# Rewriting the hand-written order of the items on each engine of a two-layer transformer kernel

## The chip, the cores and the metric

The kernel runs on one core of one Trainium2 chip. The metric is the device time of one execution in microseconds (us). The median of three runs of the kernel before is 270.03 us (269.78 to 270.17).

## What is computed

Six stages follow each other, each with a residual sum and a layer norm over 128 features. There are 8 sequences of 128 rows.

```python
x = _layernorm(x + _L0_attn_ref(x, ...))      # 16 heads of 8, causal softmax attention
x = _layernorm(x + _L0_xattn_ref(x, ctx_1024, ctx_1024, fside, mask, ...))  # masked softmax, weights times fside
x = _layernorm(x + _L0_ffn_ref(x, ...))       # router, top 2 of 8 low-rank experts
x = _layernorm(x + _L1_attn_ref(x, ...))      # projection, 40-tap memory filter, projection
x = _layernorm(x + _L1_xattn_ref(x, ctx_1024, ctx_1024, ...))  # retention: decayed scores, group norm, silu gate
x = _layernorm(x + _L1_ffn_ref(x, ...))       # silu(a)*b, two 512x512 gelu layers, projection
```

## The kernel before

Everything stays on the chip: the weights are loaded once, eight sequences of 128 rows are kept in one buffer, and all engines work on different stages at once. The norms are numbered 0 to 5 in the order of the stages; from stage 2 on the work goes by pairs of sequences, j = 0 to 3.

The two softmax attentions and the retention share one pipeline. Its unit is a quad: one sequence of one of the three cores (A0, A1, RET), in the order of `QUADS`; quads 0 to 15 are softmax, 16 to 23 retention. A softmax quad n has four units i of four heads each:

- `M.n.i` and `S.n` on TensorE (L954, L957, L974): mask and scores into five score banks of PSUM
- `max.n.i` on VectorE (L696), `exp.n.i` on ScalarE (L583, four activations)
- `T.n.i` on TensorE (L983): transposes of the probabilities; `copy.n.i` on VectorE (L708, L711) brings them to SBUF
- `PV.n` (L993): the values. `recip.n`, `rT.n`, `outT.n`, `y.n` normalise, project and add to the residual; `rstd.m.j` and `apply.m.j` on GpSimd are norm m of pair j (L543, and L550 for the normalised rows), `xb.m.j` adds the next bias (L560)

A retention quad has `S.n`, `decay.n.i` (L718), `PV.n`, `grab.n`, `square.j`, `spread.j` and `retY.j`. Beside these stand the projections (`firstK`, `firstQ`, `projK`, `projQ0`, `projV`, `projK4`, `projQ1`, `projQ4`), the experts (`route`, `gate`, `gatedT`, `experts`), the memory filter (`projP`, `dft`, `idft`, `memY`; `freqW` makes its weights), `xT.m.j` (transposed rows for the next stage, L1072) and the last stage, `ff.j.layer.m` (L1171 for layer 0, L1179 for layers 1 and 2) and `ffY.j` (L1189).

What sets the order is the table `ORDER`: a list of items for each engine, worked through from left to right. Each engine waits in that order on counted semaphores; nothing is reordered at run time. Up to `PV.23` all products other than the scores go round three PSUM banks, given out in the order of TensorE's list, so a product also waits until its bank's last content has been taken. Five score banks tie `M` and the retention's `S` to earlier `exp` and `decay` items in the same way. The DMAs are issued by SyncE in an order that is not in the table, apart from the four output stores.

Of the kernel before, what the change touches and what calls it, by code (L numbers as in the profile page):

```python
# [13 lines left out]
B, S, D = 8, 128, 128  # L14
# [38 lines left out]
def slot_of(g, i):  # L53
# [96 lines left out]
def make_programs():  # L150

    return {engine: [(kind, *map(int, numbers)) for kind, *numbers in (item.split(".") for item in line.split())]
            for engine, line in ORDER.items()}
# [4 lines left out]
                 projP=1, memY=1, projQ4=2, silu=1, spread=1, retY=1, ffY=1, dft=1, idft=1, freqW=1, ff=1)  # L158
# [1144 lines left out]
```

## Time and profile before

| what | value |
|---|---|
| median of three runs | 270.03 us (269.78 to 270.17) |
| the profiled execution's own time | 270.19 us |
| its span, first to last instruction | 268.4 us |
| TensorE busy | 246.8 us (92%) |
| VectorE busy | 194.1 us (72%) |
| ScalarE busy | 161.0 us (60%) |
| GpSimd busy | 86.3 us (32%) |
| HBM | 8.30 MB read, 0.52 MB written |

The shares are averages over a kernel whose stages have different limits; the table by stretches in the rows below is to be read before them. A busy TensorE is one with a matmul in its pipeline, and need not be one that starts matmuls as fast as it can. A wait is put down to what ended last.

### The profile page before, as it was taken

How to read it: one execution, taken by the hardware profiler on the slowest of the kernel's cores; microseconds unless marked ns; L12 is line 12 of the kernel's file. 1: busy time of each engine (PE TensorE's matmuls, PEld its weight loads, DVE VectorE, ACT ScalarE, POOL GpSimd, SP SyncE). 2: the span in 40 equal slices, each digit the busy share in tenths (PEclk: the TensorE clock that was granted, in tenths of full speed). 3: DMA queues.
4: the chain of work that ended last, by engine and by line, in shares of the span. 5: the costliest groups of instructions: out<-in, count | busy, mean ns of one | idle time of the engine just before them, and what ended most of it. 6: DMA issues, size and time to landing. Idle time of an engine off the chain costs nothing. (4 is left out here: it accounts for less than half of the span.)

```text
span 268.4 us, 6267 instructions
## 1 busy us (share of the span) xinstructions
PE 246.8 (92%) x2069; PEld 179.7 (67%) x2069; DVE 194.1 (72%) x518; ACT 161.0 (60%) x654; POOL 86.3 (32%) x182
## 2 busy tenths in 40 slices
PE   8889999999999999999787768999999999999990
PEld 4445666757665776575474545767789788888990
DVE  2788999999999999999999999975684720020213
ACT  4799888889899767988711151354246724184120
POOL 0260024106145713353826564245303110000124
PEclk9999999999999999999999999999999999999998
DMA  6992000000000071000000000000000000000011
GB/s 157 374 302 96 2 1 4 0 2 2 4 2 0 4 266 50 0 4 0 2 1 2 0 2 1 1 2 0 2 2 1 0 2 0 0 0 2 1 39 39
DMA packets 4382, 9.22 MB, mean 34 GB/s; under 512 B 728, under 2 KB 2815, under 8 KB 4223
## 3 DMA queue, kind: packets, MB, share of 16 engines
q1 hardware_dynamic: 4350, 8.83, 9.6%
q8 instruction: 17, 0.28, 0.4%
q14 instruction: 15, 0.11, 0.2%
HBM read 8.30 MB, written 0.52 MB: 33 GB/s over the span
## 5 line engine op out<-in xcount | busy, mean ns | idle before, releaser
L583 ACT ACTIVATE probs<-ps,nmax 128x128 f32<-128x128 f32 x256 | 91.1, 399 | 10.9 <-DVE nmax L696 10.7
L583 ACT ACTIVATION_READ_ACCUMULATOR probs<-ps,nmax 128x1 f32 x256 | 60.3, 238 | 0.0
L1179 PE MATMUL ps<-hid,wh 128*128 128x256 f32 x256 | 57.0, 380 | 0.1
L543 POOL TENSOR_TENSOR rstd<-vpe,mhalf 128x2 f32<-128x2 f32 x24 | 16.8, 702 | 115.0 <-DVE vpe L817 115.0
L1179 PEld LDWEIGHTS ps<-hid,wh 128*128 128x128 f32 x256 | 48.1, 190 | 7.6 <-issue 1.2
L696 DVE TENSOR_REDUCE nmax<-ps 128x4 f32<-128x512 f32 x64 | 41.9, 679 | 3.7 <-PE ps L974 3.5
L983 PE MATMUL ps<-ident,probs 128*128 128x128 f32 x256 | 37.1, 277 | 0.4
L983 PEld LDWEIGHTS ps<-ident,probs 128*128 128x128 f32 x256 | 29.2, 141 | 10.6 <-issue 4.0
L674 ACT ACTIVATE hid<-ps,cols 128x256 f32<-128x256 f32 x32 | 13.2, 472 | 29.4 <-PE ps L1179 29.3
L974 PE MATMUL ps<-bd,statT 32*128 32x512 f32 x192 | 27.4, 639 | 1.2 <-DVE weightsT L718 0.7
L993 PE MATMUL ps<-weightsT,vpad 128*32 128x128 f32 x768 | 25.1, 275 | 0.6 <-DVE weightsT L711 0.5
L914 DVE SCALAR_TENSOR_TENSOR hid<-ps,cols,gateA 128x256 f32<-128x256 f32 x16 | 7.5, 481 | 24.6 <-PE ps L1171 14.2
L993 PEld LDWEIGHTS ps<-weightsT,vpad 128*32 128x32 f32 x768 | 19.8, 109 | 6.9 <-issue 3.5
L550 POOL TENSOR_SCALAR X<-Z,nmean,rstd 128x128 f32<-128x128 f32 x48 | 22.3, 474 | 1.4
L718 DVE TENSOR_TENSOR weightsT<-ps,causalT 128x512 f32<-128x512 f32 x32 | 20.6, 678 | 2.0 <-PE ps L974 2.0
L708 DVE COPY weightsT<-ps 128x512 f32<-128x512 f32 x32 | 21.0, 681 | 1.1 <-PE ps L983 0.9
L711 DVE TENSOR_TENSOR weightsT<-ps,gT 128x512 f32<-128x512 f32 x32 | 21.0, 675 | 0.9 <-PE ps L983 0.8
L560 POOL TENSOR_TENSOR XB<-X,rows 128x256 f32<-128x256 f32 x20 | 14.7, 747 | 9.9 <-DMA X<-in_X 9.9
L1171 PE MATMUL ps<-statT,wi 128*128 128x256 f32 x64 | 15.1, 382 | 0.0
L919 DVE TENSOR_TENSOR ysc<-ps,rows 128x256 f32<-128x256 f32 x4 | 1.7, 421 | 17.8 <-PE ps L1189 17.8
L538 POOL COPY rexp<-recip 128x128 f32<-128x128 f32 x16 | 4.7, 293 | 29.9 <-DVE recip L797 29.9
L669 ACT ACTIVATE gateA<-ps,cols 128x256 f32<-128x256 f32 x16 | 7.3, 473 | 11.1 <-PE ps L1171 10.2
(140 smaller groups left out, 397.8 us busy)
## 6 DMA issues: line engine op xcount, KB each, us to landing
wh<-in_wh SPq DMA_DIRECT2D x1, 2048.0 KB, 7.7
rows<-in_rows SPq DMA_DIRECT2D x1, 576.0 KB, 5.2
X<-in_X SPq DMA_DIRECT2D x1, 512.0 KB, 5.7
ctxT<-in_ctxT SPq DMA_DIRECT2D x1, 512.0 KB, 6.5
wh<-in_maskI SPq DMA_DIRECT2D x1, 512.0 KB, 7.4
gT<-in_gT SPq DMA_DIRECT2D x1, 512.0 KB, 8.0
wi<-in_wi SPq DMA_DIRECT2D x1, 512.0 KB, 6.6
out<-X SPq DMA_DIRECT2D x4, 128.0 KB, 1.7
```

What stands on the lines that cost most here:

```text
L543: pool.tensor_tensor(rstd[:, m, 2 * j:2 * j + 2], vpe[:, m, 2 * j:2 * j + 2], mhalf[:, :].broadcast_to([128, 2]), ALU.pow).then_inc(rstd_r ...
L550: last = pool.tensor_scalar(X[:, b, :], Z[:, b, :], nmean[:, m, b:b + 1], rstd[:, m, b:b + 1], ALU.add, ALU.mult)
L583: last = act.activation(p, scores_ps(n, i)[:, S * h:S * (h + 1)], ACT.Exp, bias=nmax[:, u % (2 * GROUPS), h:h + 1], accum_out=rowsum[:, n ...
L696: dve.tensor_reduce(nmax[:, u % (2 * GROUPS), :], scores_ps(n, i).rearrange("p (h k) -> p h k", h=HG), AX.X, ALU.max, negate=True).then_in ...
L708: dve.tensor_copy(weightsT[:, u % RING, :, :], src).then_inc(wT, 1)
L711: dve.tensor_tensor(weightsT[:, u % RING, :, :], src, bcast(gT[:, b, :], HG), ALU.mult).then_inc(wT, 1)
L718: dve.tensor_tensor(weightsT[:, u % RING, :, :], scores_ps(n, i).rearrange("p (h q) -> p h q", h=HG), bcast(causalT[:, :], HG), ALU.mult). ...
L974: pe.matmul(scores_ps(n, i), statT[p, core, S * b:S * (b + 1)], bd[p, b, :, :].rearrange("p h s -> p (h s)"), start=core == RET, stop=True ...
L983: last = pe.transpose(bank[:, S * h:S * (h + 1)], probs[:, u % PROBS, S * h:S * (h + 1)], ident[:, :])
L993: last = pe.matmul(bank[COLG * i:COLG * (i + 1), 0:S], vpad[:, n % 2, slot_of(g, i), :], weightsT[:, unit_no(n, g) % RING, i, :], start=(g ...
L1171: last = pe.matmul(bank[:, 2 * S * i:2 * S * (i + 1)], wi[:, i, 128 * m:128 * (m + 1)], x5T[:, j, :], start=True, stop=True)
L1179: last = pe.matmul(bank[:, 2 * S * half:2 * S * (half + 1)], wh[:, layer - 1, c, o:o + 128], hid[layer - 1][:, j % 2, c, :], start=(c == 0 ...
```

## The change

`ORDER` is written anew for TensorE, ScalarE, VectorE and GpSimd. The items, their instructions, the waits and buffers of each are the same; only their order on the engine differs, and with TensorE's order the round of PSUM banks. The lists came out of a plan with a duration for each item; in the new plan `apply`, the normalised rows, has the duration that was measured in place of a shorter one. That duration itself stands nowhere in the kernel. The number of activation table loads that the order asks for goes from 17 to 15. One line more is in the file, so line numbers behind the table are higher by one.

```diff
     "PE": (
-        "firstK.0 firstQ.0 M.0.0 firstK.1 M.0.1 firstK.2 M.0.2 M.0.3 S.0 M.1.0 projV.0.0 projK.0.1 M.1.1 projQ0 T.0.0 "
...
+        "firstK.0 firstK.1 M.0.0 firstQ.0 firstK.2 firstK.3 M.0.1 M.0.2 M.0.3 S.0 M.1.0 projV.0.0 T.0.0 M.1.1 "
...
     "ACT": (
-        "firstQ.0 firstK.1 exp.0.0 exp.0.1 projK.0.1 exp.0.2 projQ0 exp.0.3 projK.1.0 exp.1.0 exp.1.1 exp.1.2 "
...
+        "firstK.1 firstQ.0 firstK.3 exp.0.0 exp.0.1 exp.0.2 exp.0.3 projK.0.1 firstQ.1 exp.1.0 exp.1.1 exp.1.2 projQ0 "
...
     "POOL": (
-        "apply.2.3 bd.2.2 rstd.4.0 xb.2.3 apply.4.0 rstd.3.3 apply.3.3 square.1 bd.2.3 vpad.20 xb.3.1 xb.3.2 xb.3.3 "
...
+        "apply.3.2 rstd.2.3 apply.2.3 bd.2.2 rstd.4.0 apply.4.0 xb.2.3 square.1 vpad.20 vpad.21 rstd.3.3 apply.3.3 "
```

**ScalarE at the start.** The kernel before: `bd` is `firstK` (four activations each), `statT` of 256 columns `firstQ`, of 512 `projQ0`, `wh` is `projK`, `probs` the exponentials, four for each unit.

```order
L610 ACTIVATE statT<-ps,bqs 128x256
L604 ACTIVATE bd<-ps,bkh,cols 128x128 x4
L583 ACTIVATE probs,rowsum<-ps,nmax 128x128 x8
L597 ACTIVATE wh<-ps,cols 128x512
L583 ACTIVATE probs,rowsum<-ps,nmax 128x128 x4
L615 ACTIVATE statT<-ps,bqs 128x512
L583 ACTIVATE probs,rowsum<-ps,nmax 128x128 x4
L597 ACTIVATE wh<-ps,cols 128x512
L583 ACTIVATE probs,rowsum<-ps,nmax 128x128 x12
L610 ACTIVATE statT<-ps,bqs 128x256
L604 ACTIVATE bd<-ps,bkh,cols 128x128 x4
```

The same place in the changed kernel, to the end of quad 1:

```order
L605 ACTIVATE bd<-ps,bkh,cols 128x128 x4
L611 ACTIVATE statT<-ps,bqs 128x256
L605 ACTIVATE bd<-ps,bkh,cols 128x128 x4
L584 ACTIVATE probs,rowsum<-ps,nmax 128x128 x16
L598 ACTIVATE wh<-ps,cols 128x512
L611 ACTIVATE statT<-ps,bqs 128x256
L584 ACTIVATE probs,rowsum<-ps,nmax 128x128 x12
L616 ACTIVATE statT<-ps,bqs 128x512
L584 ACTIVATE probs,rowsum<-ps,nmax 128x128 x4
```

The second `firstK` group (sequence 3) has moved from behind the seventh unit of exponentials to ahead of the first, and the projections stand behind the four units of quad 0 and between those of quad 1.

**GpSimd where the last stage begins.** Before; `X` from `Z` is `apply`, `rstd` its root, `XB` is `xb`, `cs` is `square`, `bd` the retention's keys:

```order
L508 TENSOR_SCALAR bd<-statT,cols 128x2x128 x4
L543 TENSOR_TENSOR rstd<-vpe,mhalf 128x2
L560 TENSOR_TENSOR XB<-X,rows 128x256
L550 TENSOR_SCALAR X<-Z,nmean,rstd 128x128 x2
L543 TENSOR_TENSOR rstd<-vpe,mhalf 128x2
```

Now:

```order
L509 TENSOR_SCALAR bd<-statT,cols 128x2x128 x4
L544 TENSOR_TENSOR rstd<-vpe,mhalf 128x2
L551 TENSOR_SCALAR X<-Z,nmean,rstd 128x128 x2
L561 TENSOR_TENSOR XB<-X,rows 128x256
L568 TENSOR_TENSOR cs<-cen,vals 128x256
```

`xb.2.3` has moved behind `apply.4.0`, for which `xT.4.0` and with it the last stage's first product wait.

**TensorE at the same place.** Before, from `PV.18`; `wvc` is `projV.2.1`, `ident,X` is `xT.4.0`, `inv,spec` is `idft.3`:

```order
L993 MATMUL ps<-weightsT,vpad 32x128 x16
L974 MATMUL ps<-bd,statT 128x512 x4
L1034 MATMUL ps<-wvc,ctxT 128x128 x4
L1072 MATMUL ps<-ident,X 128x128 x2
L1131 MATMUL ps<-inv,spec 128x128 x4
L1171 MATMUL ps<-statT,wi 128x256 x2
```

Now, from `S.20`:

```order
L975 MATMUL ps<-bd,statT 128x512 x4
L994 MATMUL ps<-weightsT,vpad 32x128 x16
L1073 MATMUL ps<-ident,X 128x128 x2
L1132 MATMUL ps<-inv,spec 128x128 x4
L1172 MATMUL ps<-statT,wi 128x256 x2
L1140 MATMUL ps<-wf,mem 128x128 x2
```

`PV.19` has come ahead of `xT.4.0`, and `projV.2.1` has gone to an earlier place, behind `projP.2`. On VectorE two items more stand ahead of `rstd.4.0` than before: `decay.19.3` and the copy of `projV.2.1`.

## Rows read from the trace of the kernel before

**Rows 1.** Windows: length, each engine's busy us (instructions), clock, DMA.

```profile
13.00:37.48 24.48, 22.63 (x193) 13.11 (x197) 21.36 (x42) 23.42 (x123) 5.97 (x13) 1.00 0.34 118
37.48:121.00 83.52, 82.10 (x834) 56.07 (x826) 79.83 (x213) 71.23 (x379) 31.74 (x71) 1.00 0.08 27
121.00:169.49 48.49, 38.31 (x397) 26.08 (x396) 46.28 (x139) 18.75 (x63) 26.90 (x52) 1.00 0.01 1
169.49:262.50 93.01, 92.43 (x614) 78.26 (x614) 38.33 (x102) 39.93 (x70) 16.60 (x32) 1.00 0.01 4
```

**Rows 2.** Waits of VectorE, 37.6 to 171 us: total, times, longest.

```profile
DVE nmax L696 <- PE ps L974: 0.8, 4, 0.2
...
DVE outT L805 <- issue: 0.2, 1, 0.2
```

**Rows 3.** Waits of TensorE from 171 us on.

```profile
PE ps L1072 <- POOL X L550: 0.3, 1, 0.3
```

**Rows 4.** Timeline of ScalarE: start, length, instruction, idle time before it.

```profile
5.71 0.47 ACT L610 ACTIVATE statT<-ps,bqs 128x256 f32<-128x256 f32 x1 [2.65 <-PE ps L1020]
6.51 1.50 ACT L604 ACTIVATE bd<-ps,bkh,cols 128x128 f32<-128x128 f32 x4 [0.33 <-PE ps L1018]
9.65 0.37 ACT L583 ACTIVATE probs<-ps,nmax 128x128 f32<-128x128 f32 x1 [1.63 <-DVE nmax L696]
...
21.41 1.64 ACT L604 ACTIVATE bd<-ps,bkh,cols 128x128 f32<-128x128 f32 x4
22.78 0.53 ACT L583 ACTIVATE probs<-ps,nmax 128x128 f32<-128x128 f32 x1
```

**Rows 5.** Timeline of VectorE: the first maxima of quads 1 to 4.

```profile
16.19 1.29 DVE L696 TENSOR_REDUCE nmax<-ps 128x4 f32<-128x512 f32 x2 [0.88 <-PE ps L974]
...
23.05 1.29 DVE L696 TENSOR_REDUCE nmax<-ps 128x4 f32<-128x512 f32 x2 [1.06 <-PE ps L974]
...
30.79 1.89 DVE L696 TENSOR_REDUCE nmax<-ps 128x4 f32<-128x512 f32 x3 [0.52 <-PE ps L974]
...
37.48 0.69 DVE L696 TENSOR_REDUCE nmax<-ps 128x4 f32<-128x512 f32 x1 [0.20 <-PE ps L974]
```

**Rows 6.** The load of `wr`: when it was issued, and its time to landing.

```profile
L469 SPq DMA_DIRECT2D wr<-in_wr x1: 576/576/576, 7.7 to 7.7; - x1
...
DMA to landing us min/median/max: 8.5/8.5/8.5
```

**Rows 7.** Timelines from quad 8's first maximum to quad 9's: VectorE, ScalarE.

```profile
65.56 1.29 DVE L696 TENSOR_REDUCE nmax<-ps 128x4 f32<-128x512 f32 x2 [0.18 <-PE ps L974]
...
69.29 0.69 DVE L711 TENSOR_TENSOR weightsT<-ps,gT 128x512 f32<-128x512 f32 x1 [0.35 <-PE ps L983]
...
72.70 0.69 DVE L696 TENSOR_REDUCE nmax<-ps 128x4 f32<-128x512 f32 x1
...
69.04 0.60 ACT L642 COPY wfreq<-ps 85x512 f32<-85x512 f32 x1
```

**Rows 8.** Timelines where the last stage begins: VectorE, GpSimd, TensorE.

```profile
167.78 0.80 DVE L867 TENSOR_TENSOR spec<-prod 85x512 f32<-85x512 f32 x1
169.90 1.87 DVE L718 TENSOR_TENSOR weightsT<-ps,causalT 128x512 f32<-128x512 f32 x3
...
159.95 0.88 POOL L550 TENSOR_SCALAR X<-Z,nmean,rstd 128x128 f32<-128x128 f32 x2
166.65 0.70 POOL L543 TENSOR_TENSOR rstd<-vpe,mhalf 128x2 f32<-128x2 f32 x1 [1.53 <-DVE vpe L817]
167.31 0.73 POOL L560 TENSOR_TENSOR XB<-X,rows 128x256 f32<-128x256 f32 x1
168.03 1.31 POOL L550 TENSOR_SCALAR X<-Z,nmean,rstd 128x128 f32<-128x128 f32 x2
...
165.85 1.08 PE L993 MATMUL ps<-weightsT,vpad 128*32 128x128 f32 x32
...
169.49 0.41 PE L1072 MATMUL ps<-ident,X 128*128 128x128 f32 x2 [0.40 <-POOL X L550]
```

133 rows, old and new, of the table ORDER are left out of this document.

## Prediction

> **What bounds the kernel now.** The work of every engine is the same after the change, so I read first the windows, to see who limits which stretch [rows 1]. From 37.48 to 169.49 us VectorE is busy 79.83 of 83.52 and 46.28 of 48.49 us. What it waits there for others comes in six kinds, 2.7 us in all, the first and the last of which are shown [rows 2]; the other 3.2 us of its idle time are gaps inside items, which an order can't remove. TensorE is busy 82.10 of 83.52 us in the first of these windows, but only 38.31 of 48.49 in the second. From 169.49 to 262.50 it is busy 92.43 of 93.01 us, and from 171 us on it waits for another engine once, 0.3 us [rows 3]. So the kernel has a head that ends when VectorE has done what the last stage needs, at `xT.4.0` (169.49, [rows 8]), and a tail of 93 us that is TensorE's own. Behind that 5.9 us follow (to the end of the span, 268.4): the last norm and store, which have the same items as before. The time can change in four ways: VectorE idle less in the first 37 us, idle more or less to 169, reach `xT.4.0` with less or more work behind it, or TensorE idle in the tail.
>
> **The start.** In the timeline of VectorE the first maximum of each of the quads 1 to 4 starts after a wait of 0.88, 1.06, 0.52 and 0.20 us for its scores [rows 5]. The scores wait for masks, masks for score banks, and these for exponentials: ScalarE is late. It is idle 1.63 us ahead of its first exponential, and then puts `firstK.3` in among the exponentials of quad 1, where it takes from 21.41 to 22.78, 1.37 us [rows 4]. The change does `firstK.3` ahead of the first exponential, in that idle time (1.64 us of work into 1.63). What it costs: one more product of TensorE stands ahead of `S.0`, and `firstQ.0` is second on ScalarE, behind 1.50 us of `firstK.1`, whose product comes earlier by `firstQ.0`'s. Following the items, `firstK.1` on ScalarE would run from 5.2 to 6.75, `firstQ.0` to 7.2, and `S.0` starts some 0.3 us later than before. That leaves 1.37 - 0.3 = 1.07 us at least. At most it is the whole idle time, 1.63, plus the 0.20 left in front of quad 4. The other moves here (`projV.0.1` early on VectorE, `projQ0` and `projK.1.0` behind the exponentials of their quad) fill waits of VectorE, so I take 1.3, nearer to the lower end. One thing has no margin: `projK4.0` now stands ahead of `T.0.2`, and needs `wr`, which lands at 7.7 + 8.5 = 16.2 us [rows 6]. By the same walk its turn comes at 16.4, so it just does not wait. Behind it would wait `T.0.2`, `T.0.3`, the masks of quad 2 and `S.2`.
>
> **The middle.** A quad can't be shorter than its loop: maximum, three units of exponentials, mask, scores, next maximum. From quad 8's first maximum to quad 9's it took 72.70 - 65.56 = 7.14 us, with one copy of 0.60 us on ScalarE in it [rows 7], so the loop itself is some 6.55 us. The change gives VectorE less to do between these two: the one `copy.7.1` less, which is 0.60 (three maxima take 1.89, so they start 0.60 apart, rows 5), and the wait of 0.35 [rows 7] need not come again. VectorE would be through in 7.14 - 0.60 - 0.35 = 6.2 us and wait some 0.35 us for its scores. A second quad (7 to 8) is as short, and `route.1` and `copy.13.2` stand closer to what they need than any of their kind before. I put 0.7 us of new waits, less 0.3 of the 2.7 that go: +0.4. Ends: -1.0, if over a third of the old waits go and no new ones come, and +2.6, if the new ones double what was there. The path that a later wait here takes is always the same: VectorE's next copies, and with them the PSUM banks that TensorE's transposes need.
>
> **Where the tail begins.** `xT.4.0` waits for `apply.4.0`, this for `rstd.4.0`. Before, `xb.2.3` (0.73 us) stands between the two on GpSimd: the root starts at 166.65, `xb.2.3` at 167.31, `apply.4.0` at 168.03 [rows 8]. It moves behind, which gives 0.7 back. On VectorE `decay.19.3` and a copy of the same width come ahead of `rstd.4.0`: three decays take 1.87 us [rows 8], so they start 0.60 apart, and the two cost +1.2. And `PV.19` is now done ahead of `xT.4.0`, where TensorE waited 0.40 [rows 8], so that the tail is shorter by it: `PV.18` took 1.08 with the overlap to its next (165.85 to 166.86 is 1.0), say -0.9. Sum -0.4. `xb.2.3` itself is needed only by `memY.3`'s sum some 3 us later. `dft.3`, 1.4 us later in VectorE's row, still ends its sum (`spec`, at 168.58 before) ahead of `idft.3`. Ends: -1.1 and +0.5, with `PV.19` held up by its bank.
>
> The two halves of `apply.4.0` took 1.31 us, those of `apply.2.3` 0.88 [rows 8]; VectorE added `spec` from two SBUF tiles at the time. I left 1.31 in the sum. The Trainium skill ("SBUF — State Buffer", Who interferes with whom) has it that a VectorE instruction with two SBUF inputs contends with a GpSimd one that reads SBUF, and the row agrees. By that rule the price comes back if the two still meet; if they don't, the sum is 0.4 lower.
>
> **The tail.** All that is left to gain is 93.01 - 92.43 = 0.58 us of idle TensorE [rows 1], 0.3 of it at `xT.3.3` [rows 3], which now has `spread.1` and `S.21` in front of it. I take -0.3; ends -0.6 and +0.7, since `PV.21`, `PV.23` and `ff.2.1.0` each come close behind the VectorE items that they need. Two table loads fewer on ScalarE cost or give nothing: it is busy 39.93 of 93.01 us there [rows 1]. In the very end `ff.2.2` and `ff.3.1` change places, and `ffY.2`, `ffY.3` stay last.
>
> **The sum** is made against the profiled execution's own 270.19 us: -1.3 + 0.4 - 0.4 - 0.3 = -1.6, so 268.6. Its median of three, 270.03, is 0.16 lower, so I say **268.5 us**.
>
> **Rivals.** (1) *TensorE bounds the middle.* By its busy time it has no room to run faster from 37 to 121 us: 82.10 of 83.52 [rows 1]. Then what ScalarE and VectorE win at the start is lost again by 121 us, and only the two last terms stay: 270.03 - 0.7 = 269.3, and within 0.2% of before (269.5 to 270.6) if either fails. Against it: weight loads fill 56.07 of those 83.52 us, so matmuls are not started back to back, and it is VectorE that shows gaps of nearly none. The Trainium skill ("Trainium Kernel Development and Optimization", Performance Expectations) calls matmul busy time a bad metric and weight-load time a good one; by that rule this rival would hardly arise. (2) *Nothing moves*: the start's gain is eaten by the shorter quads' waits (+1.3), and the handoff's 1.2 us of further copies is not made good by `PV.19`: 269.9. (3) *Slower: close steps starve VectorE.* The plan knows durations, but not the latency from one engine's end to another's start. If `route.1`, `copy.8.3`, `copy.13.2`, `copy.15.0`, `memY.3`, `projQ4.2` and `decay.20.0`, which all stand closer to their source than any of their kind in the trace of before, each add 0.5 us, that is 3.5 in place of 0.4: 270.03 + 1.5 = 271.5. It turns the sign from 2.0 us of new waits on (the 1.6 of the forecast and its 0.4), some 0.3 for each, and can be measured from 2.5 on. Against it: the distance in work is a bound only where VectorE does not wait, and three of these sit in the last part, where TensorE has idle time to move. That the order doesn't change what it says can't be: each engine's list is the program.
>
> **Chances.** Forecast (266.9 to 269.3): 0.64. Rival 1, 269.3 to 269.9: 0.11. Rival 2, 269.5 to 270.5: 0.09. Rival 3, above 270.5: 0.12. A gain beyond the forecast, where the start gives 1.8 and the tail 0.9 more: 0.04. A measurement of this kernel tells 0.2%, 0.54 us, from no change. Faster by more than that (below 269.5) is the forecast, the larger gain and a third of rival 1: 0.72. Within it: the rest of rival 1 and nearly all of rival 2, 0.15. Slower: 0.13. The range takes in the forecast and rivals 1 and 2 to 270.2, and leaves out rival 3 and the largest gains: 266.8 to 270.2.
>
> **What would show it.** In the profile after: `max.4.0` of quad 4 (37.48 before) at about 36.2, and the first exponential at 9.9; if not, the start is wrong. VectorE's waits for others between there and the tail at 3 us; 5 or more is rival 3, and TensorE's busy share at 99% with VectorE's gaps longer than 0.2 us at every quad's first maximum is rival 1. `xT.4.0` at 169.1 (169.49 - 1.3 + 0.4 + 1.2 - 0.7), `apply.4.0` directly behind its root. TensorE's last product ends at 260.9 (262.5 before). `wr` landing after 16.5, or `projK4.0` waiting for it, would make the start wrong at once.

## The result, and the profile after

| | before | after |
|---|---|---|
| median of five runs in one job | 269.78 us (269.68 to 270.17) | 266.06 us (265.14 to 266.39) |
| ratio after/before, 95% interval | | 0.9848 (0.9825 to 0.9870) |
| profiled execution, its span | 270.19 us, 268.4 us | 265.14 us, 263.3 us |

The forecast was 268.5, with a range down to 266.8: the sign is right, the gain is 3.7 us in place of 1.5, and the time lies outside the range. Three of the five runs of the changed kernel took about 1 us longer than its profiled one, at a lower mean granted clock (0.986 to 0.988 against 0.993); experiment e5 caught one of that kind in its trace. Everything that follows on the traces compares the profiled executions, 5.1 us of span apart.

The table cuts both traces at the same items. Its last three columns are VectorE's account of the stretch: for each of its instructions the time from its start to the next one's start, against the shortest usual value of its kind (the 15th percentile over the traces). What is above that is a wait where the next instruction had idle time in front of it, and a stretched instruction where it had none. These waits include the many below 0.15 us, which the view of waits leaves out; the columns are a reckoning from the traces, not a view.

| stretch | before | after | difference | work | waits | stretched |
|---|---|---|---|---|---|---|
| to `max.4.0` (quad 4's first maximum) | 37.48 | 36.38 | -1.10 | | | |
| `max.4.0` to `max.15.0` | 84.76 | 84.29 | -0.47 | +0.3 | 3.4 to 3.0 | 0.8 to 0.4 |
| `max.15.0` to `rstd.4.0` | 44.09 | 42.88 | -1.21 | +0.9 | 1.7 to 0.2 | 1.8 to 1.3 |
| `rstd.4.0` to `xT.4.0` | 3.16 | 2.66 | -0.50 | | | |
| `xT.4.0` to `ffY.3` (last product) | 90.90 | 89.10 | -1.80 | | | |
| from there to the end of the span | 8.0 | 8.0 | 0.0 | | | |

The page's head of the changed kernel: VectorE does the same items in 191.8 us of busy time (194.1 before).

```profile
span 263.3 us, 6265 instructions
...
PE 245.3 (93%) x2069; PEld 179.6 (68%) x2069; DVE 191.8 (73%) x518; ACT 158.8 (60%) x652; POOL 85.7 (33%) x182
```

Its windows, cut as in [rows 1] at quad 4's first maximum, at 121 us, at `xT.4.0` and at the last product's end (length, busy us of each engine with instructions, clock, DMA):

```profile
13.00:36.38 23.38, 22.99 (x184) 12.59 (x183) 20.86 (x41) 22.42 (x118) 8.79 (x21) 1.00 0.36 118
36.38:121.00 84.62, 83.53 (x862) 56.74 (x865) 81.21 (x219) 72.48 (x383) 30.08 (x68) 1.00 0.07 27
121.00:166.21 45.21, 37.39 (x409) 26.26 (x397) 43.87 (x134) 17.88 (x56) 26.70 (x51) 1.00 0.01 1
166.21:257.40 91.19, 90.87 (x582) 77.61 (x582) 36.89 (x100) 37.27 (x68) 16.68 (x32) 1.00 0.01 4
```

In the last window TensorE is idle 0.32 us (0.58 in [rows 1]), and no wait of it is left that the view of waits lists there. VectorE's waits for other engines from 36.5 to 166 us are one row, against the six kinds of [rows 2]:

```profile
DVE nmax L697 <- PE ps L975: 1.7, 5, 0.8
```

In VectorE's timeline the first maxima of quads 1 to 4 answer to [rows 5] (the last wait is the one in brackets), and those of quads 8 and 9 to [rows 7]:

```profile
16.31 1.89 DVE L697 TENSOR_REDUCE nmax<-ps 128x4 f32<-128x512 f32 x3 [0.78 <-PE ps L975]
...
23.00 0.69 DVE L697 TENSOR_REDUCE nmax<-ps 128x4 f32<-128x512 f32 x1 [0.26 <-PE ps L975]
...
29.69 1.29 DVE L697 TENSOR_REDUCE nmax<-ps 128x4 f32<-128x512 f32 x2
...
36.38 1.29 DVE L697 TENSOR_REDUCE nmax<-ps 128x4 f32<-128x512 f32 x2 [0.23 <-PE ps L975]
...
64.48 1.29 DVE L697 TENSOR_REDUCE nmax<-ps 128x4 f32<-128x512 f32 x2 [0.32 <-PE ps L975]
...
71.17 0.69 DVE L697 TENSOR_REDUCE nmax<-ps 128x4 f32<-128x512 f32 x1 [0.76 <-PE ps L975]
```

Quad 2 is what got shorter in the start: 6.69 us to the next first maximum, where the starts in [rows 5] are 7.74 apart. A single trace's time of `max.4.0` scatters by half a microsecond (37.01 to 37.96 in the five traces with the old start, 35.87 to 36.98 in the nine with the new one), but the means, 37.46 and 36.36, lie 1.10 apart as well. And the place where the last stage begins, against [rows 8] (GpSimd, VectorE's last addition of `dft.3`, TensorE):

```profile
163.87 0.70 POOL L544 TENSOR_TENSOR rstd<-vpe,mhalf 128x2 f32<-128x2 f32 x1 [1.59 <-DVE vpe L818]
164.68 1.38 POOL L551 TENSOR_SCALAR X<-Z,nmean,rstd 128x128 f32<-128x128 f32 x2
...
165.20 0.70 DVE L868 TENSOR_TENSOR spec<-prod 85x512 f32<-85x512 f32 x1
...
166.21 0.41 PE L1073 MATMUL ps<-ident,X 128*128 128x128 f32 x2 [0.75 <-POOL X L551]
```

### The profile page after: what moved, and what is told of

Same layout as the page of the kernel before. It is cut to its first block and busy times, and to the rows that moved or that the text cites. A ratio compares the mean times of both kernels' runs of the same rounds, so it can differ in the third digit from the quotient of the medians.

```text
span 263.3 us, 6265 instructions
## 1 busy us (share of the span) xinstructions
PE 245.3 (93%) x2069; PEld 179.6 (68%) x2069; DVE 191.8 (73%) x518; ACT 158.8 (60%) x652; POOL 85.7 (33%) x182
## 5 line engine op out<-in xcount | busy, mean ns | idle before, releaser
L584 ACT ACTIVATION_READ_ACCUMULATOR probs<-ps,nmax 128x1 f32 x256 | 58.8, 230 | 0.0
L984 PE MATMUL ps<-ident,probs 128*128 128x128 f32 x256 | 36.5, 277 | 2.1 <-ACT probs L584 1.6
L509 POOL TENSOR_SCALAR bd<-wh,cols 128x256 f32<-128x256 f32 x24 | 11.0, 479 | 17.5 <-ACT wh L598 17.5
```

Source lines behind the costliest of these rows:

```text
L584: last = act.activation(p, scores_ps(n, i)[:, S * h:S * (h + 1)], ACT.Exp, bias=nmax[:, u % (2 * GROUPS), h:h + 1], accum_out=rowsum[:, n ...
L984: last = pe.transpose(bank[:, S * h:S * (h + 1)], probs[:, u % PROBS, S * h:S * (h + 1)], ident[:, :])
```

## The experiments

Two theories stand against each other. A: the head of the kernel (all that comes ahead of `xT.4.0`) is VectorE's own time, so each us of its work, waits and stretched instructions is won at `xT.4.0` and at the end. B: TensorE, ScalarE or a chain between engines sets the pace, and VectorE's waits only mirror it. All times are medians, with the kernel before of the same job; the ratio is to that, with its 95% interval.

| run | us | before | ratio |
|---|---|---|---|
| e1_five_moves | 270.06 | 270.03 | 0.9999 (0.9976 to 1.0021) |
| e2_xb_apart_before | 268.88 | 270.03 | 0.9951 (0.9932 to 0.9970) |
| e3_xb_apart_after | 266.34 | 270.03 | 0.9855 (0.9829 to 0.9880) |
| e4_start_only | 270.88 | 270.03 | 1.0032 (1.0018 to 1.0046) |
| e5_after_again | 265.83 | 269.69 | 0.9836 (0.9798 to 0.9874) |
| e6_fill_idle | 267.25 | 269.69 | 0.9900 (0.9866 to 0.9934) |
| e7_xb_clear | 265.61 | 269.69 | 0.9833 (0.9798 to 0.9868) |
| e8_both | 267.41 | 269.69 | 0.9899 (0.9869 to 0.9929) |
| e9_start_only | 270.84 | 270.50 | 1.0023 (0.9994 to 1.0051) |
| e10_from117 | 268.50 | 270.50 | 0.9914 (0.9888 to 0.9939) |
| e11_xb23_later | 269.62 | 270.50 | 0.9965 (0.9936 to 0.9994) |
| e12_silu_first | 264.52 | 270.50 | 0.9774 (0.9749 to 0.9798) |
| e13_firstk3_only | 270.08 | 270.00 | 1.0010 (0.9983 to 1.0037) |
| e14_four_moves | 268.82 | 270.00 | 0.9964 (0.9934 to 0.9994) |
| e15_apply_apart | 265.82 | 270.00 | 0.9838 (0.9806 to 0.9870) |
| e16_undo_projk4 | 267.55 | 270.14 | 0.9907 (0.9871 to 0.9943) |
| e17_undo_firstk3 | 267.41 | 270.14 | 0.9883 (0.9852 to 0.9915) |
| e18_silu_only | 265.06 | 270.14 | 0.9812 (0.9778 to 0.9847) |

### VectorE's waits in the quads: e1

```diff
 DVE
-max.8.2 copy.7.3 copy.8.0 max.8.3
+max.8.2 max.8.3 copy.7.3 copy.8.0
...
-gate.0 copy.10.0
+copy.10.0 gate.0
...
-copy.10.2 max.11.2
+max.11.2 copy.10.2
...
-projP.1 y.12 y.13 recip.14
+recip.14 projP.1 y.12 y.13
...
-route.3 decay.17.2
+decay.17.2 route.3
```

> The kernel before with five items of VectorE's list moved, and nothing else: copy.7.3 and copy.8.0 behind max.8.3, copy.10.0 ahead of gate.0, copy.10.2 behind max.11.2, recip.14 ahead of projP.1, decay.17.2 ahead of route.3. In the trace of before VectorE lost 0.43, 0.36, 0.36, 0.16 and 0.33 us there to a wait that these moves fill, 1.6 us in all. Theory A (up to rstd.4.0 the time is VectorE's own: its instructions, plus its waits, plus what GpSimd slows it by): rstd.4.0 starts at 164.7 in place of 166.33, and the kernel takes 268.2 us. Theory B (TensorE or ScalarE bounds the middle, and VectorE's waits only mirror it): the waits come back at other items, rstd.4.0 stays within 0.4 us of 166.33 and the time within 0.4 us of 269.8.

The median didn't move. Up to quad 15 next to nothing was won: `max.4.0` to `max.15.0` took 84.62 us (84.76 before). Quad 10 got 0.58 us shorter and quad 11 0.51 longer. In quad 8 the 0.35 us ahead of `copy.7.3` [rows 7] is gone, and `max.9.0`, which waited 0.14, now waits for its scores as long as the move had won:

```profile
72.55 0.69 DVE L695 TENSOR_REDUCE nmax<-ps 128x4 f32<-128x512 f32 x1 [0.62 <-PE ps L973]
```

From quad 15 on it is otherwise: `max.15.0` to `rstd.4.0` took 43.54 against 44.09 us, since `decay.17.2` took the place of a wait and moved `route.3` past part of what stretches it (e2). So theory B holds for these places in the quads, and the trace goes with A from about 121 us on. With 0.55 us less in that stretch the median should have fallen by some of it; the interval, which reaches down to 0.65 us, doesn't exclude that, and the median doesn't show it either.

### Instructions stretched by GpSimd: e2

```diff
 POOL
-rstd.1.3 apply.1.3 vpad.17 bd.2.1 xb.2.2 xb.1.3
+xb.2.2 rstd.1.3 apply.1.3 vpad.17 xb.1.3 bd.2.1
```

> The kernel before with two additions of GpSimd moved, and nothing else: xb.2.2 ahead of rstd.1.3, xb.1.3 ahead of bd.2.1, so that they no longer run beside the two 128x16 additions of route.3, which took 0.55 and 0.76 us there in place of 0.17. Theory A: route.3 takes 1.0 us in place of 1.98, rstd.4.0 starts 0.9 us earlier, at 165.4, and the kernel takes 268.9 us. Theory B (the slowed additions lie beside a wait of another engine): route.3 is as short, but the time stays within 0.3 us of 269.8. Theory C (the two additions are slow for another reason, such as their place in the program): route.3 still takes 1.9 us.

In the kernel before, the two subtractions of `route.3` on VectorE ran beside two additions on GpSimd:

```profile
149.97 0.55 DVE L828 TENSOR_TENSOR lsub<-lg,top 128x16 f32<-128x16 f32 x1
150.44 0.76 DVE L829 TENSOR_TENSOR keep<-lg,top 128x16 f32<-128x16 f32 x1
...
149.76 1.40 POOL L560 TENSOR_TENSOR XB<-X,rows 128x256 f32<-128x256 f32 x2
```

In e2 they didn't:

```profile
149.33 0.17 DVE L827 TENSOR_TENSOR lsub<-lg,top 128x16 f32<-128x16 f32 x1
149.43 0.17 DVE L828 TENSOR_TENSOR keep<-lg,top 128x16 f32<-128x16 f32 x1
```

`route.3` took 0.99 us in place of 1.97, `max.15.0` to `rstd.4.0` 43.04 in place of 44.09, and the median is 1.15 us lower. Theory A, with its number: here a microsecond of VectorE is one of the kernel. The Trainium skill ("SBUF — State Buffer", Who interferes with whom) says that a VectorE instruction with two SBUF inputs contends with a GpSimd instruction that reads SBUF, and that one with a single SBUF input, outside the two-port modes, does not. The traces agree on both: the decay in the middle of three such additions of the changed kernel, which reads PSUM and one SBUF tile, keeps its 0.68 us, and `square.0` behind it, which reads SBUF twice, takes 0.83 in place of 0.42.

```profile
150.32 2.18 POOL L561 TENSOR_TENSOR XB<-X,rows 128x256 f32<-128x256 f32 x3
...
151.35 0.68 DVE L719 TENSOR_TENSOR weightsT<-ps,causalT 128x512 f32<-128x512 f32 x1
...
151.95 0.83 DVE L898 TENSOR_TENSOR sq<-cen 128x256 f32<-128x256 f32 x1
```

### The start: e4, e9, e13, e16, e17

e4 has the new order on all engines for what started ahead of 36.38 us in the changed kernel, and the order of before from there. e9 is the same with two projections moved at the seam, `projV.1.0` on VectorE and `projV.1.1` on VectorE and TensorE.

> The new order up to quad 4's first maximum (all items that started ahead of 36.38 us in the changed kernel, on each engine), and from there the order of before. Theory A: max.4.0 starts at 36.4, 1.1 us earlier than before, and the whole of it arrives: rstd.4.0 at 165.2, 268.7 us. Theory B (TensorE bounds the middle): max.4.0 at 36.4, but VectorE waits more from there to 121 us, and the time is 269.5 to 269.9.

> As e4_start_only (the new order up to quad 4's first maximum, then the order of before), with its seam mended: there VectorE stood 1.28 us at projV.1.0 ahead of max.4.0, which the two halves had put next to each other. projV.1.0 now comes behind max.4.2, projV.1.1 ahead of y.1. Theory A (what the start gives arrives whole): max.4.0 at 36.4, 1.1 us earlier than before, rstd.4.0 and the end 1.1 us earlier too, 268.7 us. Theory B (given back on the way to 121 us): max.4.0 at 36.4, the time 269.4 to 269.9.

Neither tests the start: `max.3.0` comes at 29.69 in e4, 1.10 us early as in the changed kernel, and then the seam, where the two orders meet, loses more than that (a wait of 1.28 us for `projV.1.0` in e4; 0.69 and 0.72 at `outT.2` and `projV.1.1` in e9). But e4 shows what happens to a difference at quad 4: `max.4.0` is 0.54 us late, and `max.8.0`, `max.15.0`, `rstd.4.0`, `xT.4.0` and `ffY.3` are late by 0.53, 0.52, 0.51, 0.51 and 0.47. What quad 4 has lost or won arrives at the end.

e13 moves `firstK.3` alone, the one item to which the prediction gave the whole term:

```diff
 ACT
-firstQ.0 firstK.1 exp.0.0
+firstQ.0 firstK.1 firstK.3 exp.0.0
...
-exp.1.2 firstQ.1 firstK.3 exp.1.3
+exp.1.2 firstQ.1 exp.1.3
 PE
-firstK.2 M.0.2
+firstK.2 firstK.3 M.0.2
...
-M.2.2 firstK.3 M.2.3
+M.2.2 M.2.3
```

> The kernel before with one item moved: firstK.3, on TensorE from behind M.2.2 to behind firstK.2, on ScalarE from behind firstQ.1 to ahead of the first exponential. Theory A (the prediction's start term): the first exponential at 9.9 to 10.1 in place of 9.65, max.3.0 and max.4.0 1.0 to 1.3 us earlier than before (36.3 to 36.5 for max.4.0), the same 1.0 to 1.3 us at rstd.4.0 and at the end: 268.7 us. Theory B (TensorE or the quads' loop gives it back): max.4.0 as early, the time 269.4 or more.

Nothing: quad 2 is as long as before, 7.74 us, though ScalarE now sits idle in it. VectorE's row of quad 2 tells why. The third maximum stands behind `projK4.0`, five instructions and 2.05 us, and ScalarE's third unit of exponentials waits 0.57 us for it (first `projK4.0` from its first to its last instruction, then the maximum, then ScalarE):

```profile
24.62 0.68 DVE L778 TENSOR_TENSOR statT<-ps,xpos 128x512 f32<-128x512 f32 x1
...
26.34 0.42 DVE L788 TENSOR_TENSOR statT<-statT,qb 128x256 f32<-128x256 f32 x1
26.68 0.68 DVE L695 TENSOR_REDUCE nmax<-ps 128x4 f32<-128x512 f32 x1
...
27.39 0.37 ACT L582 ACTIVATE probs<-ps,nmax 128x128 f32<-128x128 f32 x1 [0.57 <-DVE nmax L695]
```

So two chains limited quad 2, `firstK.3` on ScalarE and `projK4.0` on VectorE, and the new order moves both: `projK4.0` now starts at 18.71, in quad 1, where VectorE had waited. e16 and e17 put one of them back in the changed kernel.

```diff
 e16, PE and DVE
-M.2.0 projK4.0 T.0.2
+M.2.0 T.0.2
...
-T.1.0 T.1.1 PV.0
+T.1.0 T.1.1 projK4.0 PV.0
...
-copy.0.1 projK4.0 recip.0
+copy.0.1 recip.0
...
-max.2.2 outT.0
+max.2.2 projK4.0 outT.0
 e17, PE and ACT
-firstK.2 firstK.3 M.0.1
+firstK.2 M.0.1
...
-M.2.2 M.2.3
+M.2.2 firstK.3 M.2.3
...
-firstQ.0 firstK.3 exp.0.0
+firstQ.0 exp.0.0
...
-projQ0 exp.1.3
+projQ0 firstK.3 exp.1.3
```

> The changed kernel with projK4.0 put back into quad 2: on TensorE behind T.1.1, on VectorE behind max.2.2, 2.05 us there. Theory A (the start's gain is VectorE's: projK4.0 lies in its waits in the new order): max.3.0 1.1 to 1.5 us later than in the changed kernel, 30.8 to 31.2, and the end by as much, 267.2 to 267.6. Theory B (it was ScalarE alone): max.3.0 within 0.3 us of 29.69, 266.1.

> The changed kernel with firstK.3 put back among the exponentials of quad 1: on TensorE behind M.2.2, on ScalarE behind projQ0. Theory A (ScalarE and VectorE both limited quad 2, so that either move alone gives nothing and undoing either loses all): max.3.0 1.0 to 1.4 us later than in the changed kernel, the end too, 267.1 to 267.5. Theory B (only projK4.0 counts): max.3.0 within 0.3 us of 29.69, 265.8 to 266.2 (the first exponential comes 0.3 us earlier).

With `projK4.0` back, quad 2 takes 8.95 us (6.69), and the 2.0 us are there at `rstd.4.0` (165.59 against 163.55) and at `ffY.3` (257.35 against 255.31); more than expected, perhaps since its old neighbours have moved as well; VectorE waits 2.30 us ahead of quad 2 here.

```profile
22.91 0.69 DVE L694 TENSOR_REDUCE nmax<-ps 128x4 f32<-128x512 f32 x1 [2.30 <-PE ps L972]
...
31.86 1.29 DVE L694 TENSOR_REDUCE nmax<-ps 128x4 f32<-128x512 f32 x2 [0.31 <-PE ps L972]
```

With `firstK.3` back, `max.4.0` comes at 37.94 and `ffY.3` at 256.75, 1.6 and 1.4 us late. Theory A of that pair: both moves are needed. (`projK4.0` alone in the kernel before was not run.) The size that the prediction gave (1.3) was about right, for half of the reason.

### The handoff, where the tail begins: e11

```diff
 POOL
-rstd.4.0 xb.2.3 apply.4.0
+rstd.4.0 apply.4.0 xb.2.3
```

> The kernel before with one item of GpSimd moved: xb.2.3 behind apply.4.0. The prediction's price was 0.7 us, since apply.4.0 then starts right behind its root; the changed kernel shows 0.5 between rstd.4.0 and xT.4.0. Theory A (xT.4.0 waits for apply.4.0 alone): xT.4.0 0.4 us earlier, all that TensorE waits there, and 269.4 us. Theory B (another engine holds xT.4.0 up at the same time): no change, 269.7.

`rstd.4.0` to `xT.4.0` took 2.60 us (3.16 before), to `xT.4.0` 0.56 less, and TensorE didn't wait there: it came from `projV.2.1` without a gap. The median is 0.9 lower; the trace, counted from `max.15.0`, gives 0.6 to the end. The term is right at 0.55 in place of 0.7, since `apply.4.0` starts 0.1 us behind its root and takes 1.34.

### What comes next behind VectorE: e3, e7, e12, e18, e15

e3 and e7 do for the changed kernel what e2 did for the one before: move GpSimd's additions away from `gate.3` and `square.0`. To the start of the next item `gate.3` takes 2.08 us in the changed kernel and 1.41 before; its two last multiplications, before and in the changed kernel:

```profile
152.72 0.49 DVE L841 TENSOR_TENSOR gated<-axs,wexp 128x128 f32<-128x128 f32 x2
...
150.07 1.16 DVE L842 TENSOR_TENSOR gated<-axs,wexp 128x128 f32<-128x128 f32 x2
```

```diff
 POOL, e3
-xb.3.0 vpad.18 vpad.19 xb.3.1 xb.2.2 xb.1.3 square.0 rstd.3.2
+xb.3.0 xb.3.1 xb.2.2 vpad.18 vpad.19 square.0 xb.1.3 rstd.3.2
 POOL, e7
-apply.2.2 rstd.1.3
+apply.2.2 xb.2.2 rstd.1.3
...
-xb.3.0 vpad.18 vpad.19 xb.3.1 xb.2.2 xb.1.3 square.0 rstd.3.2
+vpad.18 vpad.19 square.0 xb.1.3 xb.3.0 rstd.3.2
...
-bd.2.2 rstd.4.0
+bd.2.2 xb.3.1 rstd.4.0
```

> The changed kernel with three additions of GpSimd moved, and nothing else: xb.3.1 and xb.2.2 ahead of vpad.18, xb.1.3 behind square.0. In the changed kernel they ran beside gate.3 and square.0 of VectorE, which took 2.02 and 0.83 us in place of 1.35 and 0.42. Theory A: both are short, rstd.4.0 starts 1.1 us earlier, at 162.5, and the kernel takes 264.9 to 265.0 us against the 266.06 of the changed kernel (ratio to before 0.982 against 0.985). Theory B: as short, but the time stays at 266.0 (265.1 to 266.4).

> The changed kernel with four additions of GpSimd moved, and nothing else, this time clear of dft.2's last addition too (which took 1.9 us in place of 0.7 in e3_xb_apart_after): xb.2.2 ahead of rstd.1.3, xb.1.3 and xb.3.0 behind square.0, xb.3.1 behind bd.2.2. Theory A (VectorE's time is the bound from 121 us on, and two-input additions on GpSimd stretch VectorE's): gate.3 1.4 us in place of 2.02, square.0 0.42 in place of 0.83, rstd.4.0 at 162.5, and 1.1 us less than the changed kernel in the same job, 265.0 where that takes 266.06. Theory B: both short, but another wait takes their place, under 0.3 us of gain.

In e3 `gate.3` and `square.0` are short again (1.46 and 0.33 us), but the additions met another victim, `dft.2`'s addition of two SBUF tiles, 1.88 us where it takes 0.70 alone:

```profile
145.37 2.10 POOL L558 TENSOR_TENSOR XB<-X,rows 128x256 f32<-128x256 f32 x3
...
146.36 1.88 DVE L865 TENSOR_TENSOR spec<-prod 85x512 f32<-85x512 f32 x1
```

The median, 266.34, is theory B's, and in the trace the granted clock fell as well, from 158.3 us on (see e5).

In e7 VectorE is free of it: `decay.19.0` starts at 155.56, 0.73 us earlier than in the changed kernel. Then it waits 0.24 and 0.69 us for TensorE (`projQ4.2`, `projP.3`), and `rstd.4.0` is even later; the median, 265.61, is e5's (265.83) within the noise. TensorE stands idle because ScalarE loads a table and does `silu.1` before it copies the rows of `xT.3.2`, whose product had ended at 156.82:

```profile
155.83 1.28 ACT L653 ACT_TABLE_LOAD   x1
157.12 0.47 ACT L653 ACTIVATE vals<-ps,cols 128x256 f32<-128x256 f32 x1
157.50 0.36 ACT L630 COPY xTs<-ps 128x256 f32<-128x256 f32 x1
...
158.00 1.19 PE L1144 MATMUL ps<-xTs,wr 128*128 128x256 f32 x4 [1.18 <-ACT xTs L630]
```

So behind VectorE lies the next chain: norm, transposed rows, ScalarE's copy, product. (The granted clock also fell in e7's profiled execution, from 158.9 us on, which makes the second of these waits longer; see e5.) e12 takes ScalarE's part out of it.

```diff
 ACT, on top of e7
-gatedT.3 spread.0 silu.1 xT.3.2
+gatedT.3 silu.1 spread.0 xT.3.2
```

> e7_xb_clear with one item of ScalarE moved: silu.1 ahead of spread.0. There VectorE, 0.57 us earlier at decay.19.0 than in the changed kernel, lost this and more at projQ4.2 (0.37), inside it (0.1) and at projP.3 (0.69), because projQ4.2 waited 1.18 us for the copy of xT.3.2, which stood on ScalarE behind a table load of 1.28 and silu.1. Now silu.1 with its table load lies in ScalarE's idle time ahead of spread.0. Theory A (after VectorE this chain through ScalarE is the next limit): xT.3.2's copy directly behind its product, projQ4.2 0.6 us earlier, TensorE's idle time shorter by as much and the clock up more often, rstd.4.0 at 162.9, 264.3 us. Theory B (the chain of norms on GpSimd is the limit): projQ4.2 earlier, but VectorE still waits for projP.3, 265.0 to 265.6 as e7_xb_clear.

264.52 us, the fastest kernel of all, with a ratio of 0.9774 where the changed kernel has 0.9848 (0.9836 in e5). `max.15.0` to `rstd.4.0` takes 42.21 us (42.88 in the changed kernel, 43.52 in e7), and both table loads now lie in ScalarE's idle time:

```profile
152.59 1.28 ACT L653 ACT_TABLE_LOAD   x1
154.31 0.47 ACT L653 ACTIVATE vals<-ps,cols 128x256 f32<-128x256 f32 x1 [0.45 <-PE ps L1149]
154.81 1.28 ACT L660 ACT_TABLE_LOAD   x1
...
157.54 0.37 ACT L630 COPY xTs<-ps 128x256 f32<-128x256 f32 x1 [0.97 <-PE ps L1070]
...
158.06 1.10 PE L1144 MATMUL ps<-xTs,wr 128*128 128x256 f32 x4 [0.55 <-ACT xTs L630]
```

Its profiled execution took 265.14 us like the changed kernel's, since `max.4.0` came at 36.98 in it, 0.6 us later. Part of the distance between the two medians is the granted clock, which stayed up in all four runs of e12 (0.994 or more).

e18 has `silu.1` ahead of `spread.0` without e7's moves.

> The changed kernel with silu.1 ahead of spread.0 on ScalarE and nothing else. In the changed kernel xT.3.2's copy starts 0.23 us behind the end of its product; it was 0.7 us in e7_xb_clear. Theory A (ScalarE's order limits only once GpSimd's additions are out of VectorE's way): 0.2 us less idle time of TensorE ahead of projQ4.2, the two levels of the clock as before, 265.9 to 266.1. Theory B (the 0.2 us is enough to keep the clock up): all runs at 0.992 or more, 265.0 to 265.2.

265.06 us, with `rstd.4.0` at 163.48 (163.55 in the changed kernel's trace). The trace shows no more than theory A expects of it; the median lies where theory B put it, at the time of the changed kernel's profiled execution, 265.14, whose clock stayed up too. But two of its five runs have the lower clock again (265.77 and 265.81, at 0.989), where theory B wanted none. Whether 0.2 us less idle time helps isn't settled by so few executions. From here to e12 the traces show 0.6 us less between `max.15.0` and `rstd.4.0` (42.81 and 42.21), which is e7's moves; the intervals of the two ratios overlap.

e15 goes one step further, on top of e12.

```diff
 DVE
-rstd.4.0 grab.18 dft.3 grab.19 decay.20.0 decay.20.1
+rstd.4.0 grab.18 decay.20.0 decay.20.1 dft.3 grab.19
 PE and ACT
-xT.4.0 idft.3 ff.0.0.0
+xT.4.0 ff.0.0.0 idft.3
```

> e12_silu_first with decay.20.0 and decay.20.1 ahead of dft.3 on VectorE, so that apply.4.0 no longer runs beside dft.3's last addition, and idft.3 behind ff.0.0.0 on TensorE and ScalarE, since its input then comes later. Theory A (apply.4.0 takes 0.88 in place of 1.38): xT.4.0 0.5 us earlier, of which TensorE keeps some 0.2 after its wait for the copy of xT.4.0: 264.3 us. Theory B (the meeting isn't what slows apply.4.0): 1.38 again, and the later dft.3 costs 0.3 us, 264.9.

The meeting is what slows `apply.4.0`: without `dft.3`'s addition beside it, it takes 0.88 us, and `xT.4.0` comes 2.14 us after `rstd.4.0` (2.64 in e12). But the kernel is slower, 265.82: `dft.3` now holds its PSUM bank longer, `ff.0.0.0`, the first product of the last stage, waits 0.96 us for that bank, and `xT.4.0` to `ffY.3` takes 90.93 us in place of 89.23.

```profile
164.03 0.88 POOL L548 TENSOR_SCALAR X<-Z,nmean,rstd 128x128 f32<-128x128 f32 x2
...
166.42 1.13 PE L1169 MATMUL ps<-statT,wi 128*128 128x256 f32 x4 [0.96 <-DVE prod L860]
```

### The granted clock: e5, e6, e8

e5 is the changed kernel itself, unedited. e6 moves `projV.2.1` (1.06 us of TensorE) from behind `projP.2` to ahead of `spread.0`, on TensorE and VectorE; e8 is e6 and e7 together.

> The changed kernel as it is, for comparison on the same chip with the next three. Its five runs so far lay at two levels, 265.1 to 265.2 us with a granted clock of 0.993 over the run and 266.1 to 266.4 with 0.986 to 0.988. In the kernel e3_xb_apart_after TensorE was busy 0.03, 0.38 and 0.44 us in the three us from 156 on, and the granted clock then fell to 0.50 for 3 us. Theory A (the same happens in the changed kernel in some executions, where TensorE is busy 0.60, 0.00, 0.41 and 0.69 us from 155 to 159): both levels come again. Theory B (the two levels belong to the chip or the hour): one level.

> The changed kernel with projV.2.1 moved on TensorE (1.06 us, from behind projP.2 to ahead of spread.0) and its copy on VectorE (0.6 us, to ahead of spread.0); VectorE's work ahead of rstd.4.0 is the same. It puts 1 us of work into TensorE's idle time at 155.6 to 158.3. Theory A (this idle time is what lets the clock fall): the slower level is gone, all runs at 265.0 to 265.4 us, clock 0.992 or more. Theory B (the clock falls for another reason): the median stays at 266.0. On VectorE's side nothing is to be had: rstd.4.0 within 0.3 us of 163.55 in both.

> The moves of e6_fill_idle and of e7_xb_clear together. Theory A for both: the gains add, rstd.4.0 at 162.4, no run with a clock under 0.992, 264.0 to 264.2 us, the fastest of all so far. If the clock's fall is not caused by that idle time: 265.0. If contention isn't on the path: 265.1 to 265.4.

In e5 both levels came again (264.94, and four of 265.82 to 266.12), and its profiled execution caught what the first one had not. It is 0.66 us ahead of the first at `decay.19.0` (0.61 of that from ahead of `max.15.0`) and 0.68 behind at `rstd.4.0`. In its windows from 156 us on TensorE was busy 0.76 of 2 us, and then the granted clock fell to 0.50, that is 1.2 GHz in place of 2.4, for some 3 us:

```profile
156.00:158.00 2.00, 0.76 (x3) 0.58 (x4) 2.00 (x4) 1.50 (x3) 1.73 (x4) 0.92 0.00 0
158.00:160.00 2.00, 2.00 (x7) 1.53 (x7) 1.22 (x4) 0.00 (x0) 0.18 (x1) 0.50 0.01 4
160.00:162.00 2.00, 2.00 (x29) 1.88 (x32) 1.58 (x5) 0.37 (x1) 1.30 (x3) 0.73 0.00 0
```

`projQ4.2` took 2.02 us there, and 1.10 in the first execution, whose window from 156 to 158 had 0.41 us of TensorE and kept its clock:

```profile
156.00:158.00 2.00, 0.41 (x2) 0.20 (x2) 1.97 (x7) 1.97 (x4) 1.62 (x5) 1.00 0.00 0
```

So theory A of e5 holds as to the place and the price (1.3 us at `rstd.4.0`), but the busy time in front hardly tells one execution from the other. Filling the idle time failed: in e6 TensorE then stood idle 0.89 us at `xT.1.3`, VectorE waited 0.56 us for `dft.2`'s product, `xT.3.2` started at 158.09 only, and the clock fell all the same, before 160 us. e8 is as slow. That the fall is set off by this idle time was therefore not shown; that it takes about 1 us of the change's gain, where it comes, was. e12's profiled execution is without it. Nor does the fall belong to the new order: the trace of e9, which has the order of before there, shows it at 161.5 us, and 23 of the 89 runs of the kernel before in the jobs of e1 to e18 have a mean clock below 0.99, against 7 of 10 of the changed kernel.

### Do the parts add up: e10, e14

e10 is the order of before for all that started ahead of 117 us, and the new order from there. e14 has four single moves in the kernel before: those of e2, e11 and e13, and `decay.17.2` ahead of `route.3` as in e1.

> The order of before for all items that started ahead of 117 us, and the new order from there. Theory A (most of the gain lies behind 117 us: 1.2 us less of waits and slowed instructions on VectorE to rstd.4.0, 0.5 at the root of norm 4, 1.8 in the tail, none of it needing the new start): rstd.4.0 at 165.1 (166.33 before), the last product's end 3.5 us earlier, 266.5 us where the clock stays up, 267.5 where it falls. Theory B (the later gains hang on the start and the quads, which set how much VectorE has left to do at 117 us): rstd.4.0 within 0.4 us of before, 268.2 to 269.0.

> The kernel before with four single moves together: firstK.3 as in e13, xb.2.2 and xb.1.3 as in e2, decay.17.2 ahead of route.3 as in e1, xb.2.3 behind apply.4.0 as in e11. Theory A (from quad 4 on each is won whole, and they add): 1.1 + 1.0 + 0.4 + 0.55 = 3.0 us, 266.8 us where the clock stays up. Theory B (they share a limit, such as the chain of norms and copies that held e7 up): under 2 us, 268 or more.

e10 is inconclusive for the stretch to `rstd.4.0`: its seam cost 0.97 us by `max.15.0`, and the clock fell at 160.6 us in the profiled execution. With that fall `max.15.0` to `rstd.4.0` took 44.09 us, as much as in e5 (44.17), where the clock fell too, so nothing in it speaks for a gain that hangs on the start. For the two terms behind it speaks plainly: `rstd.4.0` to `xT.4.0` took 2.64 us and `xT.4.0` to `ffY.3` 89.20, as in the changed kernel, so these 2.2 us don't hang on the start. e14 gained 1.2 us at the median, where e2 and e11 alone have 1.0 and 0.55 in their traces, `decay.17.2` some 0.3 (the wait that it fills) and `firstK.3` nothing: two thirds of the sum. In its trace, of an execution of 270.13 us, VectorE then waits 0.71 us for `projQ4.2`, the chain that held e7 up, with the granted clock at 0.60 from 160 to 162 us. How much of the missing third is the chain and how much the clock isn't separated.

## Why the prediction was wrong, step by step

**The bound** was read rightly only in part. From 121 us on VectorE sets the end, and the tail is TensorE's own (e2, e10). In the quads VectorE is not the bound where e1 filled its waits, though it shows next to no gap: together they took as long. From first maximum to first maximum three quads of 15 took 6.69 us before and six now, close to the 6.55 us that the prediction gave the loop; what sets the length of the others was not tested. Of the 3.2 us that it called gaps inside items 2.7 are; the rest are waits too short for the view.

**The start**, -1.3, measured -1.10. First exponential at 9.99 (9.9 forecast), `max.4.0` at 36.38 (36.2). The reason was half of it: `firstK.3` alone gives nothing (e13), and what the forecast called filling waits of VectorE, in passing, is the other half (e16). The chain from masks to exponentials that it followed ended one unit early: the scores of quad 2 wait for `exp.1.2`, which stands ahead of `firstK.3`.

**The middle**, +0.4, is the step that failed. Without the 1.2 us of added work, which the prediction had in the term of where the tail begins (the handoff), the trace shows -0.8 in the quads and -2.1 from there to `rstd.4.0`: -2.9, of which by the table waits are 1.9 and stretched instructions 0.9. The term took 0.3 us off the named waits (2.7 us) and added 0.7 of new ones. But of those that the view lists only 1.7 us are left in all, new ones included. From `max.15.0` on the waits of the table fell from 1.7 to 0.2 us, and none of the close steps listed starved VectorE: at `route.1` it waits 0.04 us, and quad 8's predicted wait came (0.76 at `max.9.0`) in a quad that is 0.45 us shorter. Even its lower end, -1.0, was too high. And one cost had no term at all: stretched instructions, 2.6 us from `max.4.0` to `rstd.4.0` before, 1.7 after. That GpSimd is the cause is shown for `route.3`, 1.0 us (e2), and for `gate.3` and `square.0` (e3, e7); for the rest it is not. The new order freed `route.3` and stretched those two by 1.1 us in its place, so this cost explains less of the miss than the waits do. The prediction knew the mechanism, from `apply.4.0`, and applied it to that single place; `route.3` at 1.97 us, among three others at 0.92 to 1.28, was in the trace. By experiment 1.05 us of such a gain are shown in the kernel before (e2, at the median too) and 0.55 in a trace (e1, from `max.15.0` on); which moves gave the rest of the -2.9, the 0.8 in the quads above all, stays open.

**The handoff** was right: two more VectorE items +1.2 (the work columns add up to +1.2), `xb.2.3` -0.5 in place of -0.7 (e11), `PV.19` -1.0 for -0.9 (by the length of such an item in the trace; it was not moved alone). `apply.4.0` met `dft.3`'s addition again, and 1.38 us were right to leave in. **The tail**, -0.3, measured -0.8 without `PV.19`: of TensorE's waits and slow handovers behind `xT.4.0`, 1.8 us against the usual pace by a like reckoning from the traces, 1.0 is left. It was sized by its idle time alone (0.58), and not all that a handover costs is idle time: from `ff.2.0.3` to `ff.1.1.0` the next product started 0.28 us later than usual before, with 0.12 us of it idle. e10 shows that the gain doesn't hang on the start; no run takes it apart.

So the steps measure -1.1, -2.9, +1.2, -0.5, -1.0 and -0.8, together -5.1, the difference of the two spans.

**The rivals.** None held: TensorE does not bound the middle to the point of 269.3, the handoff's copies were made good, and the close steps never cost what their rival asked for. (Rival 2's terms, +1.3 in place of +0.4 and no `PV.19`, add up to 270.2 and not to 269.9; no chance turns on it.) What kept the median from 265.1 is a thing that no rival had, the granted clock. The larger gain, which the prediction gave 0.04, was to come from the start and the tail; it came mostly from the middle.

## What to carry to other kernels

Before pricing a reordering, compare each small instruction's duration with its own kind: one that takes three times as long beside GpSimd is time that an order can give back, and it shows in no list of waits. A wait is worth its length only where its engine sets the pace, and where two chains limit one stretch, one move alone gave nothing (e13), and undoing either lost the whole gain (e16, e17). After a gain on the bounding engine, look for the chain that was just hidden: here a table load and one small item of ScalarE.

## What the runs showed of the hardware that was not expected

GpSimd additions of some 0.72 us each, alone or in a row of up to three, cost a VectorE instruction with two SBUF inputs 0.4 to 1.2 us (0.17 to 0.55 and 0.76 for 128x16, 0.42 to 0.83 for 128x256, 0.70 to 1.88 for 85x512), so the smallest lost most for its size. Against `apply.4.0` it was GpSimd that lost, 0.88 to 1.38, while VectorE's 0.70 stayed. And in the same program with the same order the granted clock fell to 0.50 for some 3 us in one profiled execution and not in the other, behind a stretch near 156 us in which TensorE was mostly idle in both.
